# Convolution preparation on VectorE alone, three unsplit chunks, and own staging for wk and wq

**Profiler page.** How to read it: one execution, slowest core, us unless ns; L and a number is a source line. 1 busy time by engine, 2 the same in 40 slices (tenths; PEclk the granted TensorE clock), 3 DMA queues, 4 the chain that set the end, 5 groups by cost and what they waited for, 6 DMA issues and landing times.

```text
span 274.4 us, 4074 instructions; the slowest of 8 cores (269.3 to 274.4 us)
## 1 busy us (share of the span) xinstructions
PE 233.1 (85%) x1514; PEld 201.9 (74%) x1514; DVE 214.2 (78%) x430; ACT 115.5 (42%) x270; POOL 127.9 (47%) x85
## 2 busy tenths in 40 slices
PE   7687767897879897379999997978989799999991
PEld 7587757786778895247878885756768698989981
DVE  3899999999999989944787687893898766654444
ACT  4324343343532565424797988781710201101000
POOL 4899998784265049520033335174493414040000
PEclk9989998899999999658999999997999999999998
DMA  6974244325335874540005153153400002001022
GB/s 148 312 224 120 59 135 117 115 71 161 114 104 163 188 275 160 163 153 0 4 0 178 75 173 89 19 222 97 145 0 2 0 0 76 2 30 49 2 76 76
DMA packets 9380, 28.12 MB, mean 102 GB/s; under 512 B 1680, under 2 KB 1680, under 8 KB 9360
## 3 DMA queue, kind: packets, MB, share of 16 engines
q1 hardware_dynamic: 9360, 27.85, 32.4%
HBM read 25.75 MB, written 2.10 MB: 102 GB/s over the span
## 4 chain that ended last, share of the span: by engine, by line
DVE 45%; PE 33%; issue 10%; DMA 6%; ACT 4%; SPq 0%; POOL 0%; POOLq 0%; DVEq 0%; ACTq 0%
PE bank L1186 11%; DVE conv_w_kv L691 10%; DVE weight_stage L691 8%; PE bank L1098 7%; DVE x_split L691 5%; DMA weight_stage<-in_wk 3%; DVE conv_sums L691 3%; PE bank L1149 3%; PE bank L1112 3%; DMA weight_stage<-in_conv_w_kv 2%; PE bank L1086 2%; DVE scores_and_probs L767 2%; DVE scores_and_probs L691 2%; PE bank L1201 2%; DVE conv_w_q L691 2%
## 5 line engine op out<-in xcount | busy, mean ns | idle before, releaser
L1018 PE MATMUL bank<-x_split,conv_w_kv 128*128 128x256 f32 x384 | 54.4, 299 | 15.4 <-DVE conv_w_kv L691 12.5
L1018 PEld LDWEIGHTS bank<-x_split,conv_w_kv 128*128 128x128 f32 x384 | 50.1, 201 | 19.9 <-DVE conv_w_kv L691 12.9
L1186 PE MATMUL bank<-ffn_w,x_T 128*128 128x512 f32 (+4 forms) x288 | 53.4, 341 | 0.1
L1186 PEld LDWEIGHTS bank<-ffn_w,x_T 128*128 128x128 f32 x288 | 46.5, 188 | 4.3 <-DVE ffn_w L691 0.3
L691 DVE TENSOR_TENSOR conv_w_kv<-weight_stage,conv_w_kv 128x512 fp32r<-128x512 f32 (+1 forms) x25 | 34.9, 1417 | 0.1
L385 POOL TENSOR_TENSOR ffn_w<-weight_stage,ffn_w 128x1162 fp32r<-128x1162 f32 x6 | 17.5, 2919 | 36.4 <-ACT ffn_w L486 36.4
L486 ACT ACTIVATE conv_w_kv<-weight_stage 128x512 fp32r<-128x512 f32 (+1 forms) x25 | 18.4, 746 | 37.5 <-DVE weight_stage L691 36.9
L691 DVE TENSOR_TENSOR weight_stage<-weight_stage 128x512 f32<-128x512 f32 (+1 forms) x32 | 27.3, 858 | 1.7 <-DMA weight_stage<-in_conv_w_kv 1.4
L426 POOL TENSOR_TENSOR ln_rstd<-ln_var_eps,minus_half 128x1 f32<-128x1 f32 x8 | 4.4, 549 | 51.7 <-DVE ln_var_eps L821 51.7
L561 ACT ACTIVATE scores_and_probs<-scores_and_probs,score_neg_max 128x128 f32<-128x128 f32 x64 | 24.8, 391 | 4.9 <-DVE score_neg_max L772 4.9
L1018 PE MATMUL bank<-x_split,conv_w_q 128*128 128x256 f32 x192 | 24.2, 285 | 2.9 <-DVE conv_w_q L691 2.8
(11 more groups left out here) (105 smaller groups left out, 419.6 us busy)
## 6 DMA issues: line engine op xcount, KB each, us to landing
weight_stage<-in_conv_w_kv SPq DMA_DIRECT2D x7, 768.0 KB, 6.1
weight_stage<-in_ffn_w SPq DMA_DIRECT2D x8, 581.0 KB, 4.1
weight_stage<-in_conv_w_q SPq DMA_DIRECT2D x8, 384.0 KB, 4.2
x_raw<-in_xT SPq DMA_DIRECT2D x8, 257.0 KB, 6.6
x_tile<-in_x SPq DMA_DIRECT2D x4, 512.0 KB, 4.8
out<-residual_sum SPq DMA_DIRECT2D x8, 256.0 KB, 2.2
weight_stage<-in_wv SPq DMA_DIRECT2D x2, 512.0 KB, 4.0
weight_stage<-in_wk SPq DMA_DIRECT2D x2, 512.0 KB, 10.3
```

The source lines that it names most:

```text
L1018: last = nc.tensor.matmul(banks[ACC[e][pl // 2]][:, pl % 2 * UQ:(pl % 2 + 1) * UQ], w[:, a, pl, f * P:(f + 1) * P], xs[:, c, b, pl, :], st ...
L1186: mm = nc.tensor.matmul(ps_f[b % 2][n][:, 0:z0 - a0], x1T[:, b % 2, a, kc, :], wf[kc][c][:, a0:z0], start=(kc == 0 and i == 0), stop=(n == ...
```

**Starting point.**

| | before |
|---|---|
| time, median of 3 (range) | 275.93 us (275.12 to 276.13) |
| profiled execution: time of its slowest core, which is its span | 274.4 us |
| spans of the 8 cores in that execution | 269.3 to 274.4 us |
| TensorE busy | 233.1 us (85%) |
| VectorE busy | 214.2 us (78%) |
| ScalarE busy | 115.5 us (42%) |
| GpSimd busy | 127.9 us (47%) |
| DMA traffic | 28.12 MB, mean 102 GB/s |

**Reference program.**

```python
x = conv_general_dilated(inputs, conv_w, (1,), 'SAME') + conv_b      # 1024 -> 3*256
q, k, v = split(x, 3)                                                # blocks of 128 tokens
qh, kh, vh = q @ wq + bq, k @ wk + bk, v @ wv + bv                   # 16 heads of 64
p = softmax(where(causal, qh @ kh.T / 8, -1e9))
x1 = layernorm(inputs + ((p @ vh) @ wo + bo) @ proj_w + proj_b)
gate = softmax(x1 @ W_gate.T) - sigmoid(x1 @ W_thr.T + b_thr) / 8    # 8 experts
w = max(gate, 0); w = w / sum(w)
out = layernorm(x1 + x1 @ W_base.T + b_base + 2 * sum_e w_e * (x1 @ A_e.T) @ B_e.T)
```

**Modification.**

- Chunks 1, 4 and 7 of the convolution are not split: TensorE multiplies their mixed planes and weights as plain fp32, one product in place of three (`whole_products`).
- All mixing and all low parts go to VectorE. GpSimd keeps masks, constants, the inverse roots of the layer norms, and now issues the loads of the input rows as DMAs that add to the projection's bias, loaded before.
- wk and wq get staging of their own in the space of x_split's chunks 2 and 3, loaded once the second sweep has used these.
- v is copied without its bias, half of it by ScalarE; the bias is added to the heads' output.
- No warm-up products; the dense layer's bias is added by VectorE; a first product of the middle bank of the dense layer is put ahead of the transpose of h; the last block's output is normalised and stored in three parts, the last by a DMA that ScalarE issues.

```diff
-POOL_X = (1, 2, 6, 7)
-POOL_Q = (1, 4)
-WARM_UP = 9
+WHOLE = (1, 4, 7)
+SPLIT = [c for c in range(CC) if c not in WHOLE]
+WARM_UP = 0
...
+    xw = {c: at(f"x_planes_whole{c}", [P, PLANES, UQ], F32, B_XS + 8192 * c) for c in WHOLE}
+    stage_wk = [at(f"wk_stage{i}", [P, HE], F32, B_XS + 16384 + 4096 * i) for i in range(2)]
+    stage_wq = [at(f"wq_stage{i}", [P, HE], F32, B_XS + 24576 + 4096 * i) for i in range(2)]
...
         def load_job(n):
+            if kind in ("wk", "wq"):
+                sp.wait_ge(conv_used, chunks_used("q", 2 if kind == "wk" else 3))
+            elif before in (CC - 1, 2 * CC - 1) and is_whole(before):
+                sp.wait_ge(acc_done, KV_F if before < CC else KV_F + Q_F)
+            elif before is not None and is_whole(before):
+                sp.wait_ge(conv_used, chunks_used(*JOBS[before]))
...
+        def add_tile(b):
+            pool.wait_ge(xt_bias_loaded[b], 16)
+            nc.gpsimd.dma_start(xt[b][:], ins["x"][b], accum_op=ALU.add).then_inc(xt_loaded[b], 16)
...
     def _(dve):
+        def mix_x(c):
+            src, t = xraw[c % XRING], mixed_x(c)
+            outer = tt(t[:, 0:2, :], src[:, :, 0:UQ], src[:, :, 1:UQ + 1], ALU.subtract)
+            tt(t[:, 2, :], src[:, 1, 0:UQ], src[:, 0, 1:UQ + 1], ALU.add)
+            tt(t[:, 3, :], src[:, 0, 1:UQ + 1], src[:, 1, 0:UQ],
+               ALU.subtract).then_inc(x_mixed if c else first_inner_mixed, 1)
+        def sum_w(n):
+            r = raw(n)
+            tt(r[:, 3, :], r[:, 1, :], r[:, 2, :], ALU.add).then_inc(w_sum, 1)
+        def split_chunk(c):
+            if c in NTH:
+                split_x(c)
+                for i in range(len(PIECES)):
+                    split_piece(c, i)
...
+        for c in range(2, CC):
+            mix_x(c)
+            mix_w(c)
+            split_chunk(c)
...
     def _(pe):
+        def whole_products(sweep, c, f, group):
+            e = f + sweep * KV_F
+            w = source(JOB["q" if sweep else "kv", c])
+            for pl in group:
+                last = nc.tensor.matmul(banks[ACC[e][pl // 2]][:, pl % 2 * UQ:(pl % 2 + 1) * UQ],
+                                        w[:, pl, f * P:(f + 1) * P], xw[c][:, pl, :],
+                                        start=(c == 0 and pl in (0, 3)),
+                                        stop=(c == CC - 1 and pl in (1, 2)), skip_group_check=True)
```

More of the change, by code:

```diff
@@ L230, in emit @@
     y_done, ys_hi, ys_lo = sem("attn_out_done"), sem("attn_out_hi"), sem("attn_out_lo")
+    xt_bias_loaded = [sem(f"x_tile_bias_loaded{i}") for i in range(BLK)]
     xt_loaded = [sem(f"x_tile_loaded{i}") for i in range(BLK)]
-    xb_ready = sem("x_plus_bias_ready")
     proj_done, res1_ready, x1_ready, x1b_ready = sem("proj_done"), sem("res1_ready"), sem("x1_ready"), sem("x1b_ready")
@@ L283, in source, with mixed_x @@
         return raw(n)[:, 1:STAGE_ROWS, :] if JOBS[n][0] in ("kv", "q") else raw(n)
+    def mixed_x(c):
+        return xw[c] if c in WHOLE else planes[NTH[c] % 2]
     def wait_x_split(eng, c):
[L287 to L290, removed]
+        eng.wait_ge(x_lo, NTH[c] + 1)
     def wait_loaded(eng, n):
@@ L294, in wait_loaded, with is_whole, runs, lo_parts @@
         eng.wait_ge(stage_loaded[slot], 16 * place)
+    def is_whole(n):
+        return JOBS[n][0] in ("kv", "q") and JOBS[n][1] in WHOLE
+    def runs(c):
+        return PIECES if c else FIRST_PIECES
+    def lo_parts(n):
+        return len(runs(n)) if n < CC else 1
     def split_count(n):
-        return max(n + 1 - CC, 0) + sum(len(pieces) for pieces in PIECES[:n + 1])
-    def lo_parts(n):
-        return len(PIECES[n]) if n < CC else 1
+        return sum(lo_parts(i) for i in range(n + 1) if not is_whole(i))
     def pieces(n):
         before = split_count(n - 1) if n else 0
-        return [(slice(run[0], run[-1] + 1), before + i + 1) for i, run in enumerate(PIECES[n])]
+        return [(slice(run[0], run[-1] + 1), before + i + 1) for i, run in enumerate(runs(n))]
+    def chunks_used(kind, c):
+        return c + 1 if kind == "kv" else CC + c
     SCALAR_STEPS = ((("f", 0),), (("p", 0),), (("p", 1), ("b", 0)), (("f", 1),), (("f", 2),), ())
-    VECTOR_STEPS = ((), (), (), (("b", 0),), (), ())
-    VECTOR_LATE = (("f", 4), ("f", 6))
-    VECTOR_JOBS = [job for step in VECTOR_STEPS for job in step] + list(VECTOR_LATE)
+    VECTOR_STEPS = ((("wo", 0), ("wo", 1)), (("f", 0),), (("p", 0),), (("p", 1), ("b", 0)), (("f", 1),), (("f", 2),))
     block = ctx.enter_context(nc.Block())
@@ L354, in _ @@
             load_job(c)
-        for n in range(CC, JOB["wk", 0]):
+        BIASES = ((bq[:], ins["q_bias"]), (bk[:], ins["k_bias"]), (bo[:], ins["o_bias"]), (bv[:], ins["v_bias"]),
+                  (bt[:, 0:1], ins["b_thr"].partition_broadcast(P)))
+        for n in range(CC, len(JOBS)):
             load_job(n)
[L357 to L363, removed]
+            if n == JOB["q", 2]:
+                for dst, src in BIASES:
+                    sp.dma_start(dst, src).then_inc(bias_loaded, 16)
             if n == JOB["b", 0]:
-                sp.wait_ge(v_ready, V_GROUPS)
-                load_tile(0)
+                load_tile_bias(0)
+                load_tile_bias(1)
             if n == JOB["f", 5]:
                 sp.wait_ge(s_done, 2 * HP)
-                load_tile(1)
-                load_tile(2)
+                load_tile_bias(2)
+                load_tile_bias(3)
         sp.wait_ge(o_done, HP)
-        load_tile(BLK - 1)
         sp.dma_start(bb[:], ins["b_base"].partition_broadcast(P)).then_inc(bb_loaded, 16)
@@ L376, in _ @@
                 sp.wait_ge(out_ready, 2 * b + h + 1)
-                cols = slice(h * ST, (h + 1) * ST)
+                cols = slice(*out_parts(b)[h])
                 sp.dma_start(out[b][:, cols], res[b % 2][:, cols]).then_inc(stored[b % 2], 16)
-        for i in range(2):
-            sp.wait_ge(stored[i], 32 * (BLK // 2))
+        sp.wait_ge(stored[0], 32 * (BLK // 2))
+        sp.wait_ge(stored[1], 32 * (BLK // 2) + 16)
     @block.gpsimd
     def _(pool):
[L384 to L420, removed]
+        def add_tile(b):
+            pool.wait_ge(xt_bias_loaded[b], 16)
+            nc.gpsimd.dma_start(xt[b][:], ins["x"][b], accum_op=ALU.add).then_inc(xt_loaded[b], 16)
         def inverse_root(b, i):
@@ L437, in _ @@
         nc.gpsimd.memset(minus_half[:], -0.5).then_inc(zeroed, 1)
[L438 to L445, removed]
+        pool.wait_ge(zeroed, 5)
         nc.gpsimd.affine_select(out=mask[:], in_=mask[:], compare_op=ALU.is_ge, fill=MASKED, base=0,
@@ L449, in _ @@
                                 pattern=[[-1, P]], channel_multiplier=1).then_inc(masks, 1)
[L450 to L467, removed]
+        for b in range(BLK):
+            add_tile(b)
         inverse_root(0, 0)
-        add_proj_bias(3)
-        split_lo(JOB["f", 7])
-        pool.wait_ge(bb_loaded, 16)
         for b in range(2):
-            add_base_bias(b)
             inverse_root(b + 1, 0)
@@ L526, in split_hi @@
             elif kind == "wv":
-                wait_x_split(act, CC - 1)
-            elif kind in ("wq", "wo"):
-                act.wait_ge(conv_used, CC - 1 + {"wq": 2, "wo": 4}[kind])
+                act.wait_ge(x_mixed, CC - 1)
+                wait_x_split(act, SPLIT[-1])
+            elif kind == "wq":
+                act.wait_ge(conv_used, chunks_used("q", 1))
+            elif kind == "wo":
+                act.wait_ge(conv_used, chunks_used("q", 3))
+                for job in (("wk", 0), ("wk", 1), ("wq", 0), ("wq", 1)):
+                    act.wait_ge(lo_done[JOB[job]], 1)
             elif kind in ("p", "b"):
@@ L606, in _ @@
         split_piece(0, 0)
-        split_piece(0, 1)
         split_first_x(1)
-        split_piece(0, 2)
-        split_piece(0, 3)
-        split_x(1)
-        for c in range(1, CC):
-            split_piece(c, 0)
-            if 4 <= c < CC - 1:
-                split_x(c + 1)
-            for i in range(1, len(PIECES[c])):
+        for i in range(1, 4):
+            split_piece(0, i)
+        for c in SPLIT[1:]:
+            split_x(c)
+            for i in range(len(PIECES)):
                 split_piece(c, i)
-            if c < 4:
-                split_x(c + 1)
         act.wait_ge(conv_b_loaded, 16)
+        hi_q(0)
+        hi_q(1)
         evacuate(0)
+        hi_q(2)
         evacuate(1)
-        split_hi(JOB["q", 0])
-        split_hi(JOB["q", 1])
         split_c(0)
+        hi_q(3)
         split_c(1)
-        split_hi(JOB["q", 2])
+        hi_q(4)
         evacuate(2)
-        split_hi(JOB["q", 3])
-        split_hi(JOB["q", 4])
-        split_hi(JOB["q", 5])
-        split_hi(JOB["q", 6])
-        split_hi(JOB["q", 7])
+        hi_q(5)
         evacuate(3)
         split_c(2)
-        split_hi(JOB["wv", 0])
-        split_hi(JOB["wv", 1])
+        hi_q(6)
         split_c(3)
-        for n in range(JOB["wk", 0], JOB["wq", 0] + 1):
+        hi_q(7)
+        for n in range(JOB["wv", 0], JOB["wq", 0]):
```

(204 more changed lines are left out.)

168 lines of the change are left out of this document (98 added, 70 removed).

**Effect.** The kernel now needs 13.7% less time.

The changed kernel takes 237.94 us (median; 237.13 to 238.77), the kernel before beside it 276.03: a ratio of 0.8628, 95% interval 0.8597 to 0.8658. 38 us are gone, almost twice the 20.9 that were forecast.

What follows compares the result with a forecast made beforehand. VectorE was taken to bound the convolution, busy 46.87 of 47.00 us. From 275.9, minus 11 (first sweep), minus 10.5 (gap before first scores), plus 2 (low parts VectorE takes over) gave about 256; likeliest 255 us, range 247 to 265.

Steps and rivals of the forecast that it cites:

- the disturbance: Convolution: VectorE and GpSimd disturb each other, 1038 ns per 128x512 addition against 678 in a quiet stretch; the change ends this.
- VectorE's price without the neighbour: Convolution: about 0.65 us per 512 columns; split chunk 7.2 us, plain 3.5, some 46 us for the first sweep.
- TensorE's work in the first sweep: First sweep: five split chunks at 6.0 us and three plain at 7.2 give 51.6 us.
- Where that work begins and ends: First sweep: from 17 us, with chunk 0 done, to near 64 instead of 75.25: 11 us less.
- The second sweep: Convolution's second sweep: about 26 us long, ending near 91 us instead of 102.1.
- The gap before the first scores: Second sweep's end to first scores: early copies of wk and wq leave about 12 of 22.5 us, gaining 10 to 11.
- Attention and after: Attention and later: VectorE takes over some ten low parts of 1.2 us from GpSimd; part hides, so 2 us added.
- The other side: Convolution's plain chunks: products at twice the estimate add about 33 us of TensorE time, end near 288 us; chance of slower 0.04.

Runs made afterwards that it cites:

- two further variants: Each against the changed kernel: wk and wq back in the staging ring, plain chunks kept, 245.09 us; ten late low parts back on GpSimd, 246.24 us.

**Why the forecast had the main cause and half the size.**

The forecast was 255 us, 247 to 265; the time came out at 237.94. The main cause of the gain is the one it named first: VectorE bound the convolution, and GpSimd's work beside it stretched its instructions. Two runs show it. With all mixing and all low parts on VectorE and the small parts of the change, but no plain chunks and no own staging for wk and wq, the kernel took 249.53 us, 26.5 of the 38 us. And with 32 additions that nobody needs put on GpSimd, the whole changed kernel took 276.05 us, as much as before; about 31 us of that are the additions', the other 7 were lost by two further variants on the same chip too, at a lower granted clock. What failed are two steps: the sum let the disturbance end in the convolution alone and added 2 us for the stages behind it, which became 7.5 us shorter; and it made the first sweep end near 64 us, which ended at 57.6.

- **VectorE's price without the neighbour: right.** The forecast took about 0.65 us for 512 columns; it was 690 ns against 1038, and VectorE was through with the first sweep's work near 50 us.
- **TensorE's work in the first sweep: 51.6 us forecast, 51.5 measured, the close match in part luck.** Split products took 0.122 us, forecast 0.124, and a plain one 0.42 us for 256 columns, forecast 0.45. These prices alone make 49.4 us; chunk 0, at 7.91 us in place of 5.85, brought it to 51.5. The 0.45 was worked out from warm-up products read as run at a low clock, but the profile grants 1.00 in their stretch (1.17 to 5.40 us). TensorE's first products were slow in the changed kernel too, about 0.2 us each for the first 18 of chunk 0, at a granted clock of 1.00; why stays open. The Trainium skill, "FP8 and Floating Point Precision", section "TensorE Precision Notes", counts four passes for a true fp32 product; by its time in this trace a plain product is 3.4 fp32r products (0.42 against 0.122 us), somewhat less.
- **Where that work begins and ends: wrong.** The forecast had chunk 0 done at 17 us and the sweep end near 64. No row shows the 17; in the kernel before, where VectorE was already stretched, TensorE ended chunk 0's 48 products near 16 us, so it looks like a time of that kernel carried into a sum that had just taken the stretch away. Chunk 0 was done at 14.04 us. The other seven chunks then took 43.6 us without a wait, where the forecast's own prices make 45.6 and its end at 64 leaves 47. So the sweep ended at 57.6 and gained 17.5 us, not 11.
- **The second sweep: nearly right,** 25.25 us against about 26. Behind it stand the plain chunks: with all chunks split and wk and wq in the common staging ring it took 33.5 us, TensorE waiting for 5.8 of them and granted a clock of 0.85, and the plain chunks, with the own staging, are worth the other 11.6 us of the total.
- **The gap before the first scores: nearly the size, its reason only in part.** It shrank from 22.5 to 9.84 us, 12.7 where 10 to 11 were forecast. The forecast gave it to the early copies of wk and wq. With these two back in the common staging ring the gap was 11.81 us, so the own staging is worth 2 at most, and with all chunks split as well it was 9.64 us without any own staging. The copies did come earlier, but a quick VectorE is enough for that: in that last run the low parts of wk were ready at 93.6 us, 2 us before the second sweep ended, in the kernel before only after its end. The rest was VectorE again: two conv_sums of 5.09 us for 0.75, two low parts of conv_q of 2.04 and 2.24 us for 0.69 each, and TensorE's products behind a wait of 6.57 us at a granted clock of 0.50, the lower of its two levels, 2.90 us for six instead of 1.52. That each of these went with the quiet GpSimd is read from the two traces; the parts were not taken apart by runs.
- **Attention and after: wrong in sign, the largest miss.** The forecast added 2 us, for ten low parts that VectorE takes over. VectorE did do more there, 54.14 us of work for 49.99, but the stage lost 5.3 us, the projection 1.3 and the dense layer 0.9. The sum used the stretched price for the convolution alone and left the neighbour out of the later stages. Of the attention's 5.3 us, TensorE's waits are 3.2 (it was idle 4.88 us before, 1.73 after), the rest is shorter busy time, at a granted clock of 1.00 for 0.97. Plain chunks and own staging have no part in it: without them the attention took 63.01 us. The ten low parts themselves hardly matter to the attention: back on GpSimd, they made it 63.76 us for 63.00. They matter to the projection, which they made 13.50 us for 11.89, a part of it clock (0.92). For the attention two parts of the change are left: GpSimd's additions of the projection's bias, which the change gives to DMAs, and v's copies, half of which go to ScalarE. The timeline of the kernel before shows one place of the first kind:

```profile
180.22 5.14 POOL L420 TENSOR_TENSOR x_tile<-x_tile,proj_b_rows 128x1024 f32<-128x1024 f32 x2 [7.43 <-DMA x_tile<-in_x]
...
180.92 2.24 DVE L691 TENSOR_TENSOR scores_and_probs<-scores_and_probs,prob_inv_sum 128x512 f32<-128x512 f32 x1
...
183.28 2.64 DVE L691 TENSOR_TENSOR scores_and_probs<-scores_and_probs,prob_inv_sum 128x512 f32<-128x512 f32 x1
...
185.97 0.66 PE L1124 MATMUL bank<-identity,scores_and_probs 128*128 128x128 f32 x4 [2.04 <-DVE scores_and_probs L691]
```

Two normalisations that take 0.69 us elsewhere take 2.24 and 2.64 under GpSimd's two additions, and TensorE waits 2.04 us. Neither the additions nor v's copies were put back in a run, so what each has of the 5.3 us is not shown.

- **The other side** (plain products at twice the price, 288 us) did not come: in the changed kernel's trace they took 0.42 us each, at a granted clock of 1.00.

**What to carry to other kernels.**

Where VectorE binds, price GpSimd's help by what it does to VectorE's instructions with two SBUF operands, not by the work it takes over: compare the same shape in a stretch where GpSimd rests. Take a removed stretch out of every stage and of every start time that the sum uses, not only of the stage where it was found. And a step that takes preparation from VectorE for dearer TensorE work can pay while VectorE is the later of the two: here plain chunks cost TensorE 0.87 us each in the first sweep, and with the own staging they were worth 11.6 us.

**What the runs showed of the hardware.**

- 32 additions of 128x512 on GpSimd, back to back, made VectorE's additions of that shape 2.3 times as long (690 to 1593 ns), and the first sweep about 31 us longer.
- Small instructions are hit too: VectorE's 128x4 scalings of the score maxima, 171 ns each in the changed kernel, had a mean of 362 ns in the attention when ten late low parts were back on GpSimd, and 376 ns in the kernel before. Copies that read PSUM kept theirs (128x512: 685 ns in the kernel before, 686 in the changed one).
- With TensorE busy throughout and the same products, the granted clock of the first sweep was 1.00 in two runs of the changed kernel and 0.87 to 0.88 in two runs with later stages edited, on another chip: 4 us in the first sweep alone (57.6 against 61.64). Whether chip or edit sets it stays open, so a comparison of kernels that keep TensorE full needs both on one chip.
